# Attention and a block-quantised FFN on eight cores: half-tile maxima, an early bias row, one-pass weight rounding

**Trace summary.** How to read it: one execution, slowest core, us unless ns; L and a number is a source line. 1 busy time by engine, 2 the same in 40 slices (tenths; PEclk the granted TensorE clock), 3 DMA queues, 4 the chain that set the end, 5 groups by cost and what they waited for, 6 DMA issues and landing times.

```text
span 80.0 us, 1645 instructions; the slowest of 8 cores (76.8 to 80.0 us)
## 1 busy us (share of the span) xinstructions
PE 59.8 (75%) x477; PEld 39.9 (50%) x477; DVE 44.1 (55%) x104; ACT 32.7 (41%) x70; POOL 40.7 (51%) x78
## 2 busy tenths in 40 slices
PE   0999990898395946499998699662938985994960
PEld 0333590675073723359784597361825422663840
DVE  2024467209997398700006365745477998999340
ACT  4100004043434450405026311449788793994710
POOL 5774825900079995730008999892058051775000
PEclk9999999659999998555999999999999999999998
DMA  0949898483000000000000000000000000001221
GB/s 0 140 99 317 221 216 337 99 323 156 0 16 0 0 0 0 0 0 0 8 0 4 0 0 0 0 8 0 0 0 0 0 0 0 4 0 45 79 80 66
DMA packets 2408, 4.44 MB, mean 55 GB/s; under 512 B 468, under 2 KB 1376, under 8 KB 2272
## 3 DMA queue, kind: packets, MB, share of 16 engines
q1 hardware_dynamic: 2088, 4.20, 18.1%
q10 hardware_dynamic: 312, 0.14, 1.3%
HBM read 3.81 MB, written 0.52 MB: 54 GB/s over the span
## 4 chain that ended last, share of the span: by engine, by line
PE 47%; DVE 17%; issue 16%; POOL 9%; ACT 6%; DVEq 1%; ACTq 0%; POOLq 0%
PE ps L413 10%; PE ps L445 6%; PE ps L498 5%; POOL wp_nat L353 3%; PE ps L531 3%; PE ps L513 2%; PE ps L580 2%; DVE h_mag L947 2%; PE ps L675 2%; ACT hid L830 2%; DVE neg_max L979 2%; DVE xq L1044 2%; POOL x_in L324 2%; PE ps L453 2%; PE ps L628 2%
## 5 line engine op out<-in xcount | busy, mean ns | idle before, releaser
L413 PE MATMUL ps<-idle 128*128 128x512 bf16 x24 | 8.2, 520 | 1.9 <-DVE idle L1112 1.9
L229 POOL TENSOR_TENSOR hq<-hid,h_mag 128x768 bf16<-128x768 f32 (+1 forms) x4 | 5.5, 1372 | 6.2 <-DVE h_mag L951 6.2
L445 PE MATMUL ps<-xnT,wqT 128*128 128x256 f32 x16 | 5.9, 519 | 2.5 <-ACT xnT L788 2.5
L270 POOL TENSOR_TENSOR rstd<-mv,neg_half 128x1 f32<-128x1 f32 (+1 forms) x6 | 3.6, 604 | 7.5 <-DVE mv L1015 4.1
L353 POOL TENSOR_TENSOR wf_nat<-wf_nat,w_mag 128x512 f32<-128x512 f32 x4 | 4.2, 1046 | 6.2 <-DVE w_mag L951 6.2
L806 ACT ACTIVATE prob<-ps 128x512 f32<-128x512 f32 x10 | 5.4, 598 | 3.7 <-PE ps L498 3.7
L991 DVE RECIPROCAL rsum<-ps 128x128 f32<-128x128 f32 x2 | 1.9, 958 | 8.6 <-PE ps L540 8.6
L324 POOL TENSOR_TENSOR x_in<-x_in,out_row 128x256 f32<-128x256 f32 x4 | 2.8, 723 | 7.5 <-ACT out_row L810 7.5
L413 PEld LDWEIGHTS ps<-idle 128*128 128x128 bf16 x24 | 2.9, 125 | 6.6 <-issue 5.7
L445 PEld LDWEIGHTS ps<-xnT,wqT 128*128 128x128 f32 x16 | 3.8, 250 | 3.6 <-issue 2.9
L580 PE MATMUL ps<-woT,attnT 128*128 128x256 f32 x16 | 3.9, 389 | 2.2 <-DVE attnT L998 2.2
(11 more groups left out here) (135 smaller groups left out, 147.6 us busy)
## 6 DMA issues: line engine op xcount, KB each, us to landing
wf_nat<-w_fc SPq DMA_DIRECT2D x2, 512.0 KB, 10.1
wp_nat<-w_proj SPq DMA_DIRECT2D x1, 1024.0 KB, 6.6
out<-y SPq DMA_DIRECT2D x4, 128.0 KB, 1.9
x_in<-x SPq DMA_DIRECT2D x2, 128.0 KB, 4.1
wkT<-wk SPq DMA_DIRECT2D x1, 256.0 KB, 6.4
wqT<-wq SPq DMA_DIRECT2D x1, 256.0 KB, 6.6
x_in<-x SPq DMA_DIRECT2D x1, 256.0 KB, 7.0
wvT<-wv SPq DMA_DIRECT2D x1, 256.0 KB, 9.8
```

The lines of the kernel that those rows point to most:

```text
L229: return engine.tensor_tensor(hq[:, t, cols].rearrange("p (b k) -> p b k", k=BLK), hid[:, t, cols].rearrange("p (b k) -> p b k", k=BLK), h ...
L413: mm(ps[:, PV0, :], idle[:, 0:P], idle[:, :], start=True, stop=True)
L445: i = mm(ps[:, Q0 + n, 0:HALF], wqT[:, k, n * P:(n + 1) * P], xnT[:, k, half(u)], start=(k == 0), stop=(k == KC - 1))
```

**Timings so far.**

- time, median of 2 runs: 81.23 us (80.73 to 81.73)
- the profiled execution's own time: 81.66 us
- its span (slowest core, core 0): 80.0 us
- spans of all cores: 76.8 to 80.0 us
- busy: TensorE / VectorE / ScalarE / GpSimd: 59.8 / 44.1 / 32.7 / 40.7 us
- mean granted TensorE clock of core 0: 0.932 of full speed
- granted clock, 30 to 40 us: 0.66

**Reference program.**

```python
x = x + xattn(layernorm(x), ctx)      # x (4, 1024, 256), ctx (4, 77, 256), 16 heads of 16
x = x + ffn(layernorm(x))             # 256 -> 1024 -> 256

def block_quant(v, m_bits=3, bk=32):  # on x, h and both weights, along the contraction
    amax = max(abs(v in blocks of 32))
    scale = 2 ** (floor(log2(amax)) - m_bits)
    return round(v / scale) * scale
def ffn(x):
    h = gelu(block_quant(x) @ block_quant(w_fc).T + b_fc)
    return block_quant(h) @ block_quant(w_proj).T + b_proj
```

**Modification.** Maxima of all tiles are taken in half tiles. The bias row of the output projection is formed and copied earlier, and GpSimd adds it to x ahead of all weight work. Values and sums of the main fills come ahead of those of the rest fill. A weight is rounded by one addition; its magnitudes are spread in a second tensor, and TensorE subtracts them with a product against a negated identity where it transposed before. Quantised columns are kept in another order inside a block group. The copies of the small key part go from ScalarE to VectorE, and the orders of all engines change.

```diff
-FILL_BANK = [2, 3, 4, 5, 7, 2, 3, 4, 5, 1]
+FILL_BANK = [2, 3, 4, 5, 7, 2, 3, 4, 5, 2]
+MAX_BANK = [2, 4, 2, 4, 0, 0, 0, 0]
...
+        def lowered(dst, rounded, magnitudes):
+
+            nc.tensor.matmul(dst, rounded, ident_bf, start=True, stop=False)
+            return nc.tensor.matmul(dst, magnitudes, neg_ident[:, :], start=False, stop=True)
...
             def round_weights(n, c):
 
                 w, m, dst = weight_quarter(n, c)
                 pool.wait_ge(s_wmag, 2 * n + c // 2 + 1)
-                g.tensor_tensor(w, w, m, ALU.add).then_inc(s_wadd, 1)
-                quarters[0] += 1
-                pool.wait_ge(s_wadd, quarters[0])
-                g.tensor_tensor(dst, w, m, ALU.subtract).then_inc(s_wq, 1)
+                g.tensor_tensor(dst, w, m, ALU.add).then_inc(s_wq, 1)
+
+            def spread_weights(n, f):
+
+                m = w_mag[n][:, f * HB:(f + 1) * HB]
+                if n:
+                    dst, m, shape = wp_spread[:, f, :, :].rearrange("p h (b i) -> p (h b) i", i=HSUB), m, [P, HB, HSUB]
+                else:
+                    dst, m, shape = wf_spread[:, 4 * f:4 * f + 4, :].rearrange("p m (b i) -> p (m b) i", i=XSUB), m, [P, HB, XSUB]
+                g.tensor_copy(dst, m.unsqueeze(2).to_broadcast(shape)).then_inc(s_wsp, 1)
...
+            bias_x(0)
+            bias_x(1)
+            bias_x(2)
+            bias_x(3)
             round_weights(0, 0)
             round_weights(0, 1)
+            spread_weights(0, 0)
             round_weights(0, 2)
             round_weights(0, 3)
+            spread_weights(0, 1)
             round_weights(1, 0)
-            bias_x(0)
-            bias_x(1)
+            round_weights(1, 1)
+            spread_weights(1, 0)
             round_weights(1, 2)
-            bias_x(2)
-            bias_x(3)
-            round_weights(1, 1)
+            round_weights(1, 3)
+            spread_weights(1, 1)
             root2(0)
             root_power(0)
-            round_weights(1, 3)
             root2(1)
+            root_power(1)
             round_x(0)
-            root_power(1)
+            round_x(1)
             root2(2)
             root_power(2)
-            round_x(1)
             root2(3)
             root_power(3)
...
             def round_hid(t):
                 pool.wait_ge(s_hmag, t + 1)
-                rounded_hid(g, t, slice(0, POOL_BLOCKS[t])).then_inc(s_hqp, 1)
+                rounded_hid(g, t, 0, slice(0, HB // 2)).then_inc(s_hqp, 1)
+                if POOL_BLOCKS[t] > HB // 2:
+                    rounded_hid(g, t, 1, slice(0, POOL_BLOCKS[t] - HB // 2)).then_inc(s_hqp2, 1)
```

VectorE's order, where it differs between the first maxima and the FFN:

```diff
+            maxima(0, 0)
+            maxima(0, 1)
+            maxima(1, 0)
+            maxima(1, 1)
             weight_block_max(0, 0)
-            maxima(0)
             weight_scale(0, 0)
+            rest_values()
             weight_magnitudes(0, 0)
...
+            ln2_add_eps(1)
             ln2_block_max(0)
-            ln2_add_eps(1)
+            ln2_block_max(1)
             ln2_scale(0)
             ln2_magnitudes(0)
-            reciprocal_sums(1)
-            ln2_block_max(1)
             ln2_scale(1)
             ln2_magnitudes(1)
+            reciprocal_sums(1)
```

More of the change, by code:

```diff
@@ L64 @@
 QUARTERS = 4
+HC = BLK // (P // (HB // 2))
+XSUB, HSUB = P // NB, P // (HB // 2)
 EPS = 1e-5
@@ L132, in xattn_ffn @@
         w_mag = [sb(f"w_mag{n}", [P, MC * D // BLK]) for n in range(2)]
-        wf_q = sb("wf_q", [P, MC, D], BF16)
-        wp_q = sb("wp_q", [P, KC, HID], BF16)
+        wf_q = sb("wf_q", [P, KC, MC, P], BF16)
+        wp_q = sb("wp_q", [P, KC, MC, P], BF16)
+        wf_spread = sb("wf_spread", [P, MC, P], BF16)
+        wp_spread = sb("wp_spread", [P, KC, 2, P], BF16)
         wfT = sb("wfT", [P, KC, HID], BF16)
         wpT = sb("wpT", [P, MC, D], BF16)
+        neg_ident = sb("neg_ident", [P, P], BF16)
         neg_wsum = sb("neg_wsum", [P, D], BF16)
@@ L186, in xattn_ffn @@
         s_bpart = sem("bias_part_step")
-        s_ident, s_fold, s_cmask = (sem(n) for n in ("fp32_identity_ready", "fold_ready", "row_masks_ready"))
+        s_ident, s_fold, s_cmask, s_neg = (sem(n) for n in ("fp32_identity_ready", "fold_ready", "row_masks_ready", "negative_identity_ready"))
         s_k, s_krest = (sem(n) for n in ("k_done", "rest_keys_copied"))
@@ L192, in xattn_ffn @@
         s_vpm, s_vpr, s_vm, s_vr = (sem(n) for n in ("v_main_done", "v_rest_done", "v_main_ready", "v_rest_ready"))
-        s_wmag, s_wadd, s_wq = (sem(n) for n in ("weight_magnitudes_ready", "weights_added", "weights_quantised"))
+        s_wmag, s_wq, s_wsp = (sem(n) for n in ("weight_magnitudes_ready", "weights_rounded", "weight_magnitudes_spread"))
         s_wt, s_wc = (sem(n) for n in ("weights_transposed", "weights_copied"))
@@ L211, in xattn_ffn @@
         s_f1, s_gelu = (sem(n) for n in ("ffn1_done", "gelu_done"))
-        s_hmag, s_hext, s_hqp, s_hqd = (sem(n) for n in ("h_magnitudes_ready", "h_mag_spread", "hq_by_pool_ready", "hq_by_dve_ready"))
+        s_hmag, s_hext, s_hqp, s_hqp2, s_hqd = (sem(n) for n in ("h_magnitudes_ready", "h_mag_spread", "first_hq_by_pool_ready", "second_hq_by_pool_ready", "hq_by_dve_ready"))
         s_hT, s_hTc, s_9T, s_9Tc = (sem(n) for n in ("hq_transposed", "hqT_copied", "added_transposed", "added_copied"))
@@ L223, in slotted, with rounded_hid @@
             return dst[:, :, 0:REST], k.unsqueeze(1).to_broadcast(shape), head_mask.unsqueeze(2).to_broadcast(shape)
[L225 to L230, removed]
+        def rounded_hid(engine, t, f, blocks):
+            n = blocks.stop - blocks.start
+            at = f * HB // 2 + blocks.start
+            dst = hq[:, t, f * HID // 2:(f + 1) * HID // 2].rearrange("p (c b i) -> p b c i", c=HC, i=HSUB)[:, blocks, :, :]
+            src = hid[:, t, at * BLK:(at + n) * BLK].rearrange("p (b c i) -> p b c i", c=HC, i=HSUB)
+            return engine.tensor_tensor(dst, src, h_mag[:, t, at:at + n].unsqueeze(2).unsqueeze(3).to_broadcast([P, n, HC, HSUB]), ALU.add)
         def weight_quarter(n, c):
@@ L455, in max_products, with max_scores @@
                 i.then_inc(s_ms, 1)
-            def max_scores(t):
-                if t == 0:
+            def max_scores(t, part):
+                s = 2 * t + part
+                if s == 0:
                     pe.wait_ge(s_xTc, 2)
[L461 to L472, removed]
+                    for n in range(G):
+                        pe.wait_ge(s_qb[n], 1)
+                elif s == 1:
+                    pe.wait_ge(s_krest, G)
+                elif s < 4:
+                    pe.wait_ge(s_mx, s - 1)
+                elif s == 4:
                     for n in range(G):
@@ L475, in max_scores_part @@
                         pe.wait_ge(s_qc[n], 2)
-                max_products(t, range(2 * part, 2 * part + 2), Q0)
+                else:
+                    pe.wait_ge(s_mx, s)
+                max_products(t, range(2 * part, 2 * part + 2), MAX_BANK[s])
             def max_transpose(u):
-                pe.wait_ge(s_mx, 6 if u else 2)
+                pe.wait_ge(s_mx, 8 if u else 4)
                 for n in range(2):
@@ L504, in scores_rest @@
                 if u:
-                    pe.wait_ge(s_mTc, 2)
-                    pe.wait_ge(s_mx, 6)
+                    pe.wait_ge(s_exp, MAIN_FILLS[1][0] + 1)
                 else:
@@ L519, in way, with main_values, main_sums @@
                 return prob[:, x, v % G, (v // G) * P:(v // G + 1) * P]
-            def attend_rest(u):
-                x = REST_FILL[u]
-                pe.wait_ge(s_exp, x + 1)
+            def main_values(u):
+                pe.wait_ge(s_exp, MAIN_FILLS[u][-1] + 1)
+                if u:
+                    pe.wait_ge(s_att, 1)
+                else:
+                    pe.wait_ge(s_vm, 2)
+                    pe.wait_ge(s_obc, 1)
+                for g in range(G):
+                    for j, x in enumerate(MAIN_FILLS[u]):
+                        mm(ps[j * BLK:(j + 1) * BLK, PV0, g * HALF:(g + 1) * HALF], v_main[:, GP * g + j, :], prob[:, x, g, :],
+                           start=(g == 0), stop=False, skip_group_check=True)
+            def main_sums(u):
                 if u:
@@ L527, in attend_rest, with rest_sums, rest_values_out @@
                 else:
+                    pe.wait_ge(s_exp, REST_FILL[0] + 1)
                     pe.wait_ge(s_sums, 3 * WAYS)
[L529 to L537, removed]
                 for v in range(WAYS):
                     for j, x in enumerate(MAIN_FILLS[u]):
-                        i = mm(ps[j * BLK:(j + 1) * BLK, PV0 + 1, 0:P], sum_main[:, v, :, :, :].rearrange("p r w i -> p (r w i)"), way(u, x, v),
-                               start=False, stop=(v == WAYS - 1), skip_group_check=True)
+                        mm(ps[j * BLK:(j + 1) * BLK, PV0 + 1, 0:P], sum_main[:, v, :, :, :].rearrange("p r w i -> p (r w i)"), way(u, x, v),
+                           start=(v == 0), stop=False, skip_group_check=True)
+            def rest_sums(u):
```

(179 more changed lines are left out.)

46 lines of the change are left out of this document (25 added, 21 removed).

**Forecast.** From 42 to 60 us a chain through VectorE's and GpSimd's program orders was taken as the bound. Gains of 4.5 and 1 us, less 1.2 and 1, made 3.3 us: 77.8 us forecast, range 75.0 to 80.6.

**Effect.** Change in run time: -14.6%.

The changed kernel takes 69.4 us (median of 11 runs, 69.16 to 69.62) against 81.57 us (10 runs). The ratio is 0.8537, 95% interval 0.8502 to 0.8572: 12.2 us faster, where 77.8 us with a range of 75.0 to 80.6 had been forecast. Its slowest core spans 67.6 us, and all cores lie between 66.7 and 67.6.

A forecast was written before the change was run, and what follows sets the result against it.

The forecast's parts named there:

- The bound by GpSimd: Middle, 42 to 60 us: less GpSimd work lets the second norm's root and second half's output products come earlier; 4.5 us gained.
- the root of tile 1: Second root of the second norm on GpSimd: forecast to start near 47 or 48 us, not 52.56.
- the bias adds: GpSimd's adds of the bias row, ahead of the weights: 2.8 us, at about 31 to 34 us.
- The spreads: Four added GpSimd spreads of weight magnitudes, 1536 columns together: estimated at 3.1 us from 1.05 us per 512 columns.
- Maxima in halves, and the start: Start of the kernel: taking maxima in half tiles was to gain 1 us.
- Values and sums of the first half: TensorE, middle: the second half's scores stand behind them, listed against the change without a price.
- The clock: TensorE's half clock of the 30s: counted only in the slow case, met again over more work.
- its slow case: Early bias adds delay weight rounding past 34 us, weight products wait at half clock: 83.3 us; slower by over 2%: 0.12.
- Weight products on TensorE: TensorE, 64 weight products for 32 transposes: about 2.4 us more, half in its gaps, so 1.2 us lost.
- the sum: Whole kernel: 4.5 us gained in the middle plus 1 at the start, less 1.2 and less 1, is 3.3 us.
- The FFN gives back 1 us: FFN at the end, VectorE and ScalarE nearly full: gives back perhaps 1 us of the gain.
- The start of the FFN: First FFN product on TensorE, at 60.24 us before: forecast at 56 to 57 us.

**Why the prediction was right in direction, with a gain too small by 9 us.**

**Main cause of the measured outcome.** The kernel before had two limits in parallel up to the second half's output products: GpSimd's weight rounding, behind which the root of the second norm and then VectorE's reciprocals stood, and TensorE's side, whose order left gaps with half-clock stretches behind them. The change took away both, and each hid a part of what the other was worth. With the weights put back to two passes alone, the kernel took 77.28 us in place of 69.4 (7.9 more), 4.4 less than the kernel before beside it: that is what the rest of the change brings without the lighter rounding. With the key copies, the bias row, the first half's values and sums and the maxima all put back and one-pass weights kept, it took 78.83 us against 81.49: 2.7 us is what the lighter rounding brings without the rest. Alone they bring 7 us, together 12.2, so that about 5 us come only with both. With two passes and the late values and sums together it took 77.14, no more than with two passes alone, though the late values and sums alone had cost 5.2 us. With the key copies, the bias row and the values and sums back in their old places it took 77.29.

**The bound by GpSimd: mechanism right, sizes wrong.** The prediction followed GpSimd's late root to VectorE's scale, the second half's reciprocals and the output products, and gave that 4.5 us. The chain is real: with two passes put back VectorE waited 6.36 us for the root, and TensorE 7.16 us behind it. But the weights were forecast to be done near 46 us and the root of tile 1 to start at 47 to 48; they came at 37.3 and 39.20. Most of this is the start of the weight work: the bias adds ahead of it were put at 31 to 34 us and ran at 24.64 to 27.4, 6.6 us earlier, since TensorE's products ahead of the row had moved up. The spreads were priced at 3.1 us by a pass of two inputs; 512 columns with one input took 0.61 us against 1.05 with two, and all four spreads 2.05. "GPSIMD Engine Reference" of the Trainium skill, section "Engine selection", calls GpSimd about twice as slow as VectorE for two-input elementwise operations; here an addition of two 128x256 operands took 0.73 us on GpSimd and 0.42 on VectorE, 1.7 times (VectorE's had one operand in PSUM).

**Maxima in halves, and the start: mis-sized.** The start was given 1 us, for the maxima in halves alone, and brought 5.4 on the slowest cores. By the traces these are 2.2 us ahead of the first Q product (its gap went from 2.18 to 0.17), 1.7 from eight Q products at full clock (3.63 to 1.97 us), and 1.6 between them and the transposed maxima. The prediction did not speak of the first two. The gap came from two copies of the small key part, which left ScalarE, where the copies of x had waited behind them: put back alone, they cost 1.6 us (71.01). Whole-tile maxima behind the weight reductions cost 1.2 (70.64).

**Values and sums of the first half: the sign was wrong.** The prediction listed it against the change, without a price, that the second half's scores stand behind them. They fill time in which TensorE had waited for maxima. Moved back behind those scores, the kernel took 74.59 us, 5.2 more.

**The clock: read as a risk, not as a term.** The profile before showed a granted clock of 0.66 between 30 and 40 us, and the prediction used it only for its slow case. With the late values and sums, two cores with the same gaps, one at half clock and one not, took 10.1 and 7.1 us from the second half's transposed maxima to the first half's spread reciprocals. So 3.0 us of that run's stretch were the clock alone, and about 2.3 the gaps. What decides whether a gap is followed by the half clock is open: with the key copies on ScalarE a gap of 1.8 us left the Q products at full clock on all eight cores, and in the kernel before the gap of 2.2 us or more was followed by half clock on some cores and not on others.

**Weight products on TensorE: the size in the sum was about right.** 64 products for 32 transposes were priced at 2.4 us, half of it lost. They started 0.055 us apart, 1.8 us for the extra 32. The loss is real, since TensorE is now busy almost without gaps there: the chain that ended last passes through three of their four groups, about 2.7 us in all, so the extra half costs about 1.3 us by this estimate, where 1.2 had been counted.

**The FFN gives back 1 us: right.** From its first product to the end it took 19.8 us before and 21.2 after, 1.4 given back.

**Step that failed:** the sum added small gains along one chain (4.5 and 1, less 2.2) and left TensorE's side of the same stretch unchanged, with its gaps and its clock at nothing. From the first half's transposed maxima to the spread reciprocals it took 18.9 us before and 13.05 after, and the start gave 5.4 us in place of 1: by the spread reciprocals 11.3 us were gained. The start of the FFN, forecast at 56 to 57 us, came at 46.4.

**What to carry to other kernels.**

Where two engines reach the same join late, speeding up either alone brings little (2.7 and 4.4 us here) and both together much more (12.2): price the stretch by the work that is left when both are lifted. Read a half-clock stretch as time that may be won, and look for work that can be moved into the gap ahead of it. A small copy ahead of a critical one in an in-order queue costs the whole wait of the small one, here 1.6 us for two copies of 0.27 us. Before two cores of one execution are compared, find the last step at which they had done the same, and measure from there.

**What the runs showed of the hardware.**

The same program with the same gaps got different clocks on the cores of one chip in one execution: with the values and sums late, cores 2 and 6 kept 1.000, while core 1 had 0.926 and needed 3.0 us more for the same products. (Its span was 4.2 us longer than core 2's; the other 1.4 us were an earlier start of core 2 by the first transposed maxima.) So the time of eight cores, set by the slowest, contains the half clock even where two cores escape it. With all eight cores at work, seven of eight cores of the changed kernel were granted 0.998 or more and the eighth 0.975, with TensorE busy 84% of the slowest core's span.
